# A tokenizer's main stage walked two steps at a time, with one PSUM bank shared by contraction and odd expands

### What is the reference?

```python
def _L0_tok_ref(x, adj, w1, w2, wp):
    ...
    xg = x.reshape(b, p, s2, f).transpose(0, 1, 3, 2)
    h = jax.nn.gelu(jnp.einsum('nm,bpmd->bpnd', adj, xg) @ w1, approximate=False)
    g = jnp.einsum('nm,bpnd->bpnd'.replace('bpnd->', 'bpmd->'), adj, h) @ w2
    out = g.reshape(b, p, f * s2) @ wp
    return out
...
    h = _L0_tok_ref(x, L0_tok_adj, L0_tok_w1, L0_tok_w2, L0_tok_wp)
    h = h + _L0_attn_ref(_layernorm(h, axis=-1), ...)
    h = h + _L0_ffn_ref(_layernorm(h, axis=-1), ...)
    return h
```

### Which lines change?

The main stage runs in rounds of four blocks, each round in 26 twos of steps. In a two, with j counting them, TensorE takes the expand of step 2j, the contractions of 2j - 2 and 2j - 1, the expand of 2j + 1, and the projections of 2j - 4 and 2j - 3. An odd expand writes its fourth bank into bank 0 of ps_g, which the even contraction uses as well; VectorE copies the even contraction's result from that bank into g_raw in SBUF, and the high and low parts of even steps are made from g_raw. An odd expand therefore waits for three things: the low part of y, the first gelu of the step before, and the copy, in this order. Gelu reads three banks and then one, where it read two and two. hidden and g_sb have four slots. A projection signals each of its two halves. The copies of h to SBUF, their statistics and the splitting of wfold follow the new order, and at the start ScalarE and VectorE wait until the last y is stored, since the larger tiles reach into the front stage's memory.

The diff, cut to its core:

```diff
+SLOTS = 4
+ROUND = 4
+ROUND_STEPS = ROUND * STEPS
+DUOS = ROUND_STEPS // 2
...
-        hidden = sb("hidden", [P, 2, NQ, PAIR])
-        g_sb = sb("g_sb", [P, 2, PARTS, PAIR], F32R)
+        hidden = sb("hidden", [P, SLOTS, NQ, PAIR])
         wfold_b = sb("wfold_b", [P, PARTS, CHUNKS - FIRST, D], F32R)
+        g_raw = sb("g_raw", [P, PAIR])
+        g_sb = sb("g_sb", [P, SLOTS, PARTS, PAIR], F32R)
         h_out = sb("h_out", [P, 2, SUBS, D])
...
+        def hid_bank(i, q):
+            return ps_g[:, 0, :] if q == NQ - 1 and i % 2 else ps_hid[:, q, :]
...
-                def expand(step, u, first=False):
+                def expand(step, i, first=False, copied=None):
                     pe.wait_ge(y_low, step + 1)
                     if not first:
-                        pe.wait_ge(gelu_done, 2 * step)
+                        pe.wait_ge(gelu_done, 2 * step - 1)
+                    if copied is not None:
+                        pe.wait_ge(g_copied, copied)
                     for n, (a, v) in enumerate(PRODUCTS):
                         for q in range(NQ):
                             rows = slice(32 * q, 32 * q + 32)
-                            last = nc.tensor.matmul(ps_hid[:, q, :], w1t[rows, a, :], y_split[rows, u, v, :],
+                            last = nc.tensor.matmul(hid_bank(i, q), w1t[rows, a, :], y_split[rows, i % 2, v, :],
                                                     start=(n == 0), stop=(n == len(PRODUCTS) - 1))
-                            if n == len(PRODUCTS) - 1 and q % 2 == 1:
+                            if n == len(PRODUCTS) - 1 and q >= NQ - 2:
                                 last.then_inc(hid_filled, 1)
-                def contract(step, u, first=False):
-                    pe.wait_ge(gelu_done, 2 * step + 2)
-                    if not first:
-                        pe.wait_ge(g_low, step - 1)
+                def contract(step, i):
+                    if i % 2 == 0:
+                        pe.wait_ge(gelu_done, 2 * step + 4)
+                    else:
+                        pe.wait_ge(gelu_done, 2 * step + 2)
                     for q in range(NQ):
-                        last = nc.tensor.matmul(ps_g[32 * q:32 * q + 32, u, :], w2pair[:], hidden[:, u, q, :],
+                        last = nc.tensor.matmul(ps_g[32 * q:32 * q + 32, i % 2, :], w2pair[:], hidden[:, i % SLOTS, q, :],
                                                 start=True, stop=True)
                     last.then_inc(g_filled, 1)
...
-                def project(step, u, n, b, first=False, fresh=False):
+                def project(step, i, first_block, first=False):
+                    n = i % STEPS
                     pe.wait_ge(g_low, step + 1)
...
-                    last.then_inc(proj_done, 1)
-                def main_pair(pair, first=False, ahead=True):
-                    for i in range(2 * STEPS):
-                        step = 2 * STEPS * pair + i
-                        if ahead or i + 2 < 2 * STEPS:
-                            expand(step + 2, i % 2)
-                        if ahead or i + 1 < 2 * STEPS:
-                            contract(step + 1, (i + 1) % 2, first=(first and i == 0))
-                        project(step, i % 2, i % STEPS, 2 * pair + i // STEPS, first=(first and i == 0),
-                                fresh=(first and i < STEPS))
+                        last.then_inc(proj_done[s], 1)
+                def main_round(r, first=False):
+                    s0, b0, d0 = ROUND_STEPS * r, ROUND * r, DUOS * r
+                    for j in range(DUOS):
+                        if first and j == 0:
+                            pe.wait_ge(y_copied[1], 2 * XTILES)
+                            expand(1, 1)
+                            continue
+                        expand(s0 + 2 * j, 2 * j)
+                        contract(s0 + 2 * j - 2, 2 * j - 2)
+                        if not first or j >= 2:
+                            pe.wait_ge(g_low, s0 + 2 * j - 2)
+                        contract(s0 + 2 * j - 1, 2 * j - 1)
+                        expand(s0 + 2 * j + 1, 2 * j + 1, copied=d0 + j)
+                        if not first or j >= 2:
+                            project(s0 + 2 * j - 4, 2 * j - 4, b0, first)
+                            project(s0 + 2 * j - 3, 2 * j - 3, b0, first)
...
-                expand(1, 1)
-                pe.wait_ge(y_copied[1], 2 * XTILES)
-                contract(0, 0, first=True)
-                main_pair(0, first=True)
-                with pe.Fori(1, BLOCKS // 2 - 1) as pair:
-                    main_pair(pair)
-                main_pair(BLOCKS // 2 - 1, ahead=False)
+                main_round(0, first=True)
+                with pe.Fori(1, BLOCKS // ROUND) as r:
+                    main_round(r)
+                end, i = STEPS * BLOCKS, ROUND_STEPS
+                contract(end - 2, i - 2)
+                project(end - 4, i - 4, BLOCKS - ROUND)
+                project(end - 3, i - 3, BLOCKS - ROUND)
+                contract(end - 1, i - 1)
+                project(end - 2, i - 2, BLOCKS - ROUND)
+                project(end - 1, i - 1, BLOCKS - ROUND)
...
                 def gelu(step, i, first=False):
                     if not first:
-                        act.wait_ge(g_filled, step - 1)
-                    for half in range(2):
-                        act.wait_ge(hid_filled, 2 * step + half + 1)
-                        nc.scalar.activation(hidden[:, i % 2, 2 * half:2 * half + 2, :],
-                                             ps_hid[:, 2 * half:2 * half + 2, :], ACT.Gelu).then_inc(gelu_done, 1)
-                def g_high_part(step, i, first=False):
-                    act.wait_ge(g_filled, step + 1)
+                        act.wait_ge(g_filled, step - SLOTS + 1)
+                    act.wait_ge(hid_filled, 2 * step + 1)
+                    nc.scalar.activation(hidden[:, i % SLOTS, 0:NQ - 1, :], ps_hid[:, 0:NQ - 1, :], ACT.Gelu
+                                         ).then_inc(gelu_done, 1)
+                    act.wait_ge(hid_filled, 2 * step + 2)
+                    nc.scalar.activation(hidden[:, i % SLOTS, NQ - 1, :], hid_bank(i, NQ - 1), ACT.Gelu
+                                         ).then_inc(gelu_done, 1)
+                def g_high_part(step, i, duo, first=False):
+                    if i % 2 == 0:
+                        act.wait_ge(g_copied, duo)
+                    else:
+                        act.wait_ge(g_filled, step + 1)
                     if not first:
-                        act.wait_ge(proj_done, step - 1)
-                    nc.scalar.copy(g_sb[:, i % 2, PART_HIGH, :], ps_g[:, i % 2, :]).then_inc(g_high, 1)
...
-                def main_pair(pair, first=False, ahead=True):
-                    for i in range(2 * STEPS):
-                        step = 2 * STEPS * pair + i
-                        if ahead or i + 3 < 2 * STEPS:
-                            y_high_part(step + 3, (i + 3) % (2 * STEPS), 2 * pair + (i + 3) // STEPS)
-                        if ahead or i + 2 < 2 * STEPS:
-                            gelu(step + 2, i + 2)
-                        if ahead or i + 1 < 2 * STEPS:
-                            g_high_part(step + 1, i + 1, first=(first and i == 0))
-                        if first and i < STEPS:
-                            for k in wfold_steps(i):
+                def main_round(r, first=False, last=False):
+                    s0, b0, d0 = ROUND_STEPS * r, ROUND * r, DUOS * r
+                    for j in range(DUOS):
+                        if first and j == 0:
+                            gelu(0, 0, first=True)
+                            copy_y(XTILES - 1, 1, 1, XTILES // 2 - 1)
+                            y_high_part(2, 2, 0)
+                            gelu(1, 1, first=True)
+                            y_high_part(3, 3, 0)
+                            for slot in range(2):
+                                for half in range(2):
+                                    act.wait_ge(y_stored[slot][half], 16 * (XTILES // 2))
+                            continue
+                        gelu(s0 + 2 * j, 2 * j, first=(first and j < 2))
+                        g_high_part(s0 + 2 * j - 2, 2 * j - 2, d0 + j, first=(first and j < 3))
+                        gelu(s0 + 2 * j + 1, 2 * j + 1, first=(first and j < 2))
+                        copy_h_at(2 * j - 4, b0, first)
+                        g_high_part(s0 + 2 * j - 1, 2 * j - 1, d0 + j, first=(first and j < 3))
+                        for i in range(2 * j + 2, 2 * j + 4):
+                            if not (last and j == DUOS - 1):
+                                y_high_part(s0 + i, i, b0)
+                        copy_h_at(2 * j - 3, b0, first)
+                        if first:
+                            for k in wfold_chunks_at(j):
                                 split_wfold(k)
-                        if i % STEPS == STEPS - 1:
```

(151 more changed lines are left out.)

### What did one profiled run look like?

The page is one execution under the profiler, slowest core; times in us unless marked ns, Lnnn a source line. Parts: engine busy times, 40 slices in busy tenths (PEclk is TensorE's granted clock), DMA queues, the critical chain, the costliest instruction groups (busy, mean ns, idle before and its releaser), DMA issues. The chain is left out here.

```text
span 2246.8 us, 40922 instructions
## 1 busy us (share of the span) xinstructions
PE 2126.2 (95%) x16432; PEld 1446.4 (64%) x16432; DVE 1068.4 (48%) x1563; ACT 1267.2 (56%) x1775; POOL 279.1 (12%) x279
## 2 busy tenths in 40 slices
PE   6999999999999999999999998599998869999998
PEld 4666776555555555555555554477776647888886
DVE  6666786423232323223232332466667665555553
ACT  4666778766666565666656564334333225665664
POOL 1111111000000000000000000210000003444442
PEclk9999999999999999999999999799999979999999
DMA  8999999222122221222122110312111126767674
GB/s 317 340 328 340 335 369 341 97 71 71 53 70 70 62 62 49 59 70 70 51 70 70 61 38 10 119 67 85 57 57 38 48 98 182 208 177 185 193 183 75
DMA packets 182591, 294.65 MB, mean 131 GB/s; under 512 B 9189, under 2 KB 116312, under 8 KB 171736
## 3 DMA queue, kind: packets, MB, share of 16 engines
q1 hardware_dynamic: 155352, 189.74, 26.1%
q0 software_dynamic: 27136, 103.41, 14.5%
HBM read 189.83 MB, written 103.28 MB: 130 GB/s over the span
## 5 line engine op out<-in xcount | busy, mean ns | idle before, releaser
L525 ACT ACTIVATE hidden<-ps_hid 128x1024 f32<-128x1024 f32 x416 | 403.7, 1022 | 352.9 <-PE ps_hid L387 352.9
L690 DVE TENSOR_TENSOR g_sb<-ps_g,g_sb 128x512 fp32r<-128x512 f32 x208 | 143.9, 692 | 683.8 <-ACT g_sb L533 683.8
L411 PE MATMUL ps_h<-wfold_b,g_sb 128*128 128x512 f32 x1536 | 387.6, 401 | 0.0
L411 PEld LDWEIGHTS ps_h<-wfold_b,g_sb 128*128 128x128 f32 x1536 | 278.3, 188 | 162.1 <-issue 106.5
L339 PE MATMUL ps_y<-xs,adjT 32*128 32x512 f32 (+1 forms) x5120 | 305.0, 393 | 8.3 <-DVE xs L611 8.3
L339 PEld LDWEIGHTS ps_y<-xs,adjT 32*128 32x128 f32 (+1 forms) x5120 | 234.0, 165 | 84.1 <-issue 18.6
L411 PE MATMUL ps_h<-wfold_a,g_sb 128*128 128x512 f32 x960 | 242.5, 401 | 0.0
L411 PEld LDWEIGHTS ps_h<-wfold_a,g_sb 128*128 128x128 f32 x960 | 173.9, 188 | 101.9 <-issue 66.2
L397 PE MATMUL ps_g<-hidden,w2pair 128*32 128x512 f32 x1664 | 221.6, 605 | 1.3 <-ACT y_out L475 1.3
L387 PE MATMUL ps_hid<-y_split,w1t 32*128 32x512 f32 x2496 | 201.0, 424 | 1.6 <-ACT hidden L525 1.3
L1671 PE MATMUL ps_hid<-pickedT,w_sb 128*128 128x512 f32 x768 | 192.1, 400 | 1.6 <-DVE pickedT L1782 1.6
(11 more groups left out here) (157 smaller groups left out, 2299.5 us busy)
## 6 DMA issues: line engine op xcount, KB each, us to landing
x_in<-in_x SPq DMA_DIRECT2D x32, 1656.0 KB, 11.2
y_dram<-y_out POOLq DMA_DIRECT2D x32, 1024.0 KB, 6.9
w_in<-in_L_ffn_w SPq DMA_DIRECT2D x32, 1024.0 KB, 7.0
y_dram<-y_out POOLq DMA_DIRECT2D x32, 640.0 KB, 8.0
y_turned<-y_dram SPq DMA_DIRECT2D x32, 640.0 KB, 5.5
y_turned<-y_dram SPq DMA_DIRECT2D x64, 256.0 KB, 3.0
y_turned<-y_dram SPq DMA_DIRECT2D x32, 512.0 KB, 4.7
wp_in<-in_L_tok_wp SPq DMA_DIRECT2D x32, 256.0 KB, 3.7
```

The source lines that it names most:

```text
L411: last = nc.tensor.matmul(ps_h[:, s, :], g_sb[:, u, a, cols], wfold_at(v, 2 * n + c), start=(n == 0 and c == 0 and m == 0), stop=(n == STE ...
L525: nc.scalar.activation(hidden[:, i % 2, 2 * half:2 * half + 2, :], ps_hid[:, 2 * half:2 * half + 2, :], ACT.Gelu).then_inc(gelu_done, 1)
L690: nc.vector.tensor_tensor(g_sb[:, i % 2, PART_LOW, :], ps_g[:, i % 2, :], high(g_sb[:, i % 2, PART_HIGH, :]), ALU.subtract).then_inc(g_low, 1)
```

### What were the times without the change?

| | us |
|---|---|
| median of 3 runs | 2249.34 |
| lowest to highest | 2248.46 to 2254.52 |
| the profiled execution | 2248.82 |
| its span in the profile | 2246.8 |
| TensorE (PE) busy | 2126.2 (95%) |
| ScalarE (ACT) busy | 1267.2 (56%) |
| VectorE (DVE) busy | 1068.4 (48%) |

### What did the forecast say?

TensorE was taken as the main stage's limit, with slack on ScalarE and VectorE. From 2249 us, 38 saved by order, 10 added for the copy wait and 4 at the start gave 2225 us, range 2207 to 2245.

### Did it help?

New time over old: 0.9958, so close to no change.

| | before | after |
|---|---|---|
| median, us | 2251.14 (6 runs) | 2241.92 (2239.65 to 2242.79, 6 runs) |
| the profiled execution, us | 2248.82 | 2242.40 |
| its span, us | 2246.8 | 2240.5 |
| TensorE busy, us | 2126.2 | 2100.4 |
| main stage in the trace, us | 382.32 to 1393.84 | 380.92 to 1386.03 |

The ratio of the times is 0.9958, with a 95% interval of 0.9948 to 0.9968: 9.2 us faster, where 24 were forecast. The main stage, from the end of the front stage's last matmul to the end of the last projection, went from 1011.5 to 1005.1 us.

A forecast was written before the change was run, and what follows sets the result against it.

The forecast's parts named there:

- The forecast's main term: Main stage, TensorE: paired contractions and paired projections save about 0.37 us per two steps, 38 us over 104 of them.
- The contractions' share: Main stage, TensorE: the second of two back-to-back contractions saves 0.12 us, an estimate at the same share as the projections.
- The wait for the copy: Before the odd expand: TensorE idles about 0.1 us per two steps until bank 0 is copied out, 10 us.
- The start: Main stage's start: ScalarE and VectorE wait for the last store of y, and projections begin a round later, 4 us.

### Why was the prediction wrong: the order of two steps was right, the start was put too low and the loop's jumps at nothing?

**The forecast's main term** was that two projections run back to back save 0.25 us and paired contractions 0.12, 0.37 us per two steps and 38 us in all. That was right. VectorE's copy of the even contraction frees the bank that the odd expand writes next; with the wait for this copy out of the way (only half of the bank copied, so that half of the even steps' contraction was left out) two steps took 9.32 us where they took 9.71 before: 0.39 us. The cause was tested by putting the odd expand between the two projections again, with the other engines' order mended so that nothing in the steady state waits: each projection then took 2.95 us, 5.90 against 5.67 for the two together, two steps took 9.54 us, and the kernel 2251.4 us, the time of before. The main cause of the 9.2 us that the change brought is thus the pair of projections with no other shape of matmul between them. The Trainium skill, "TensorEngine Tiling (Array Packing)", section "Key Properties", says that a change of the tiling mode drains TensorE. The trace agrees in that a change costs time, 0.23 us per two steps for the one place put back; that a drain takes it is not seen in the trace.

The contractions' share is read from the traces alone: 1.85 us in a row against twice 0.99, 0.13 us less. The forecast called its 0.12 an estimate at the projections' share, but 0.25 of 2.96 us, taken of 0.99, is 0.08; that the 0.12 came out was luck.

**The wait for the copy** was put at 0.1 us per two steps, 10 us. Right in the looped rounds, where the odd expand started 0.10 us later than with half the copy; in the first round, which is written out, it was 0.18, and that was not foreseen. In the profiled run it makes about 12 us.

**The start** was put at 4 us, for the wait on the last store of y and for projections that begin later (one two of steps later, where the forecast says a round). This is the first step that failed. Start and end of the main stage cost 11.3 us more than before. TensorE waited 10.4 us in four places where it had waited 2.5, and as it did so the granted clock fell to 0.50, the lower level, so that a pair of contractions took 3.4 us in place of 1.92. The forecast looked at the store alone: with the memory laid out so that nothing at the start waits for it, the start became only 1.6 us shorter, and the kernel 3.8 us faster (2238.2 us). Not in the sum were the fall of the clock and two waits: 2.1 us for y copied out of PSUM, now ahead of the odd expand, since its fourth bank is one of the front's (before, 1.3 us ahead of a contraction), and 3.8 us for the next part of y, which comes behind gelu and splits with no projections yet to fill the time. These two are read from the trace; no run took them away.

**The loop** was not in the sum at all, and this is the second step that failed. A round of 52 steps in place of 26 is the body of TensorE's loop: at 32 matmuls and 32 weight loads a step, 3328 instructions in place of 1664. Before, the five jumps back left one gap of 0.3 us in the main stage. Now each of the two jumps left TensorE idle for 2.7 to 3.0 us, and in the profiled run the clock fell behind both, so that they cost 8.9 us. Writing the rounds out took the gaps away but not the time (2242.6 us), as the wait for the copy then ended 0.09 us later in each two; with half the copy as well, writing them out brought 12.1 us (2232.0 to 2220.0), of which 5.6 lie in the main stage of the traces, in two jumps behind which the clock had not fallen. The Trainium skill, "Runtime: NRT & Kernel Launch", section "Instruction fetch mechanics", says that TensorE's instruction memory has room for 2048 instructions and is refilled ahead in order, and that a taken branch to a target outside of the current two-page window waits for a fetch. The trace agrees for the long body, where each jump left 2.68 to 2.95 us; with the body of 1664 one jump of five left 0.34. From what length a jump costs, these runs don't show.

The sum, from the two traces: 100 twos at 0.39 us are 39 us gained; the copy gave back 12, the jumps 9, start and end 11. That leaves 7 us, and the traces differ by 6.4, as 2248.82 became 2242.40. The forecast had 38 - 10 - 4.

### What carries over to other kernels?

Where one engine is busy throughout, count its changes of matmul shape, and price a neighbour of the same shape at a place in the trace where two already stand together: here that gave 0.25 us; the changed kernel showed 0.25, and undoing it cost 0.22 to 0.23. Then cost what the new order does once rather than in every step: the fill of a deeper pipeline, memory and banks that the stage before still holds, and a loop body that has doubled. A wait that is nearly hidden deserves its own run with the waited-for work cut in half, because it can also hide the gain of another edit, as it did when the loop was written out.

### What did the runs show of the hardware that had not been expected?

TensorE's wait for the copy ended sooner in looped code than in code written out: in both the copy ends 1.89 us behind the start of the contractions, and the odd expand starts at 1.95 us in the loop and at 2.04 outside of it, in all 23 twos of the first round behind its start, and in most twos of the kernel whose TensorE had no loop. What makes the difference was not tried; nor was another order of the odd expand's three waits. A gap of 2.7 to 3.0 us on TensorE was followed by the lower clock at both jumps in the trace of the changed kernel, at one of two with the start's waits for the store taken away (contractions of 1.92 and 3.36 us), and at neither with half of the copy (1.93 us at both).
